# A two-layer graph kernel: two of the 96 gathered tiles of a chunk fetched row by row on the queues of ScalarE and SyncE

**Profiler page.** The page is one execution under the profiler, slowest core; times in us unless marked ns, Lnnn a source line. Parts: engine busy times, 40 slices in busy tenths (PEclk is TensorE's granted clock), DMA queues, the critical chain, the costliest instruction groups (busy, mean ns, idle before and its releaser), DMA issues.

```text
span 5014.4 us, 43409 instructions
## 1 busy us (share of the span) xinstructions
PE 2067.4 (41%) x10559; PEld 1714.3 (34%) x10559; DVE 2555.5 (51%) x4266; ACT 252.3 (5%) x644; POOL 3052.7 (61%) x3231
## 2 busy tenths in 40 slices
PE   2344444444444444444433334333333333433434
PEld 1233333323333323333323333333333333333333
DVE  1244444444444444445455555555556556555555
ACT  0000000000000000000010000000000000000000
POOL 6266666666666666666626666666666666666664
PEclk6566666666666666666665555555555555555555
DMA  5233443333344333434425555555555555555554
GB/s 136 76 102 104 114 114 103 102 97 107 103 116 115 105 99 101 108 100 115 116 83 191 182 183 186 187 180 183 188 178 188 189 178 189 189 176 187 190 177 133
DMA packets 359060, 710.61 MB, mean 142 GB/s; under 512 B 128675, under 2 KB 215972, under 8 KB 345828
## 3 DMA queue, kind: packets, MB, share of 16 engines
q0 software_dynamic: 128960, 323.63, 23.9%
q1 hardware_dynamic: 184200, 355.51, 21.1%
q10 hardware_dynamic: 45852, 30.97, 2.0%
HBM read 682.05 MB, written 27.79 MB: 142 GB/s over the span
## 4 chain that ended last, share of the span: by engine, by line
another core or an unknown queue 37%; issue 20%; DVE 16%; DVEq 15%; PE 7%; ACT 2%; SPq 1%; DMA 1%; ACTq 0%; POOL 0%; POOLq 0%
DVEq L1616 4%; DVE psum L1607 4%; DVEq L1620 4%; DVE work L1521 4%; PE psum L710 3%; DVEq L1628 2%; DVEq L1579 1%; DVEq L1230 1%; DVE psum L1617 1%; PE psum L717 1%; ACT work L831 1%; DVEq L1228 1%; DVEq L1232 0%; ACT work L866 0%
## 5 line engine op out<-in xcount | busy, mean ns | idle before, releaser
L595 POOL DMA_INDIRECT ring<-x_table,idx_all x1584 | 1499.6, 947 | 981.9 <-issue 448.1
L1369 POOL DMA_INDIRECT ring<-kv_table,den_cols x1516 | 1432.9, 945 | 797.6 <-issue 433.3
L1404 PE MATMUL psum<-work,ring 128*128 128x42 f32 x3200 | 705.5, 419 | 429.6 <-issue 404.7
L1404 PEld LDWEIGHTS psum<-work,ring 128*128 128x128 f32 x3200 | 690.8, 332 | 457.9 <-issue 431.2
L710 PE MATMUL psum<-work 128*42 128x132 f32 x3232 | 601.3, 362 | 87.2 <-issue 64.6
L1397 PE MATMUL psum<-ring,work 126*128 126x128 bf16 x1616 | 190.6, 312 | 1053.6 <-DVE ring L1613 1012.5
L710 PEld LDWEIGHTS psum<-work 128*42 128x42 f32 x3232 | 491.8, 160 | 164.0 <-issue 75.6
L1397 PEld LDWEIGHTS psum<-ring,work 126*128 126x128 bf16 x1616 | 164.0, 145 | 1068.9 <-DVE ring L1613 1027.4
L1531 DVE TENSOR_TENSOR sumT<-sumT,psum 128x42 f32 x202 | 39.1, 194 | 839.8 <-remote 836.6
L954 DVE TENSOR_TENSOR work<-dst_pair,psum 126x1024 bf16<-126x1024 int32 x204 | 249.1, 1221 | 213.7 <-DMA dst_pair<-dst_row_dram 108.4
L1066 DVE TENSOR_TENSOR sumT<-sumT,psum 128x42 f32 x202 | 40.2, 199 | 480.6 <-PE psum L718 421.5
(11 more groups left out here) (214 smaller groups left out, 2018.7 us busy)
## 6 DMA issues: line engine op xcount, KB each, us to landing
dst_pair<-dst_row_dram SPq DMA_DIRECT2D x204, 512.0 KB
dst_pair<-dst_row_dram SPq DMA_DIRECT2D x101, 1024.0 KB
ring<-ea_dram SPq DMA_DIRECT2D x101, 1024.0 KB
ring<-x_table,idx_all POOLq DMA_INDIRECT x1584
ring<-kv_table,den_cols POOLq DMA_INDIRECT x1516
ea_pair<-ea_turned_dram SPq DMA_DIRECT2D x102, 128.0 KB
kv_table<-work ACTq DMA_DIRECT2D x16, 512.0 KB
ring<-q_table SPq DMA_DIRECT2D x202, 31.5 KB
```

What stands on the lines that cost most here:

```text
L595: pool.indirect_dma_start(x_rows[:, h * CHUNK_TILES + t, :], None, k["x_table"], bass.IndirectOffsetOnAxis(idx[h][:, t:t + 1], 0))\
L1369: pool.indirect_dma_start(kv[p % BUFS][:, t, :], None, k["kv_table"][0:NODES + WIN, :], bass.IndirectOffsetOnAxis(index[:, tile:tile + 1], ...
L1404: last = pe.matmul(sum_ps[u], message[e][:, u * GROUP + t, :], onehot[e][:, u * GROUP + t, :], start=t == 0, stop=t == GROUP - 1)
```

**Old kernel.**

| what | value |
|---|---|
| median of 3 runs | 5023.56 us (5013.69 to 5024.22) |
| profiled execution, its own time | 5016.28 us |
| its span in the trace | 5014.4 us |
| GpSimd (POOL) busy | 3052.7 us, 61% |
| VectorE (DVE) busy | 2555.5 us, 51% |
| TensorE (PE) busy | 2067.4 us, 41% |
| ScalarE (ACT) busy | 252.3 us, 5% |
| L1369, the gathers of the second layer by the table of all indices | x1516, 1432.9 us, 945 ns each |
| stretch 3500 to 4500 us: granted clock, DMA share | 0.50, 0.57 |

**Computes.**

```python
q = (x @ Wq.T).reshape(n, N_HEADS, HEAD_DIM)
k = (x @ Wk.T).reshape(n, N_HEADS, HEAD_DIM)
v = (x @ Wv.T).reshape(n, N_HEADS, HEAD_DIM)
q_i = q[dst]
k_j = k[src]
v_j = v[src]
w = w_ij.reshape(-1, N_HEADS, HEAD_DIM)
alpha = jnp.sum(q_i * w * k_j, axis=-1) / jnp.sqrt(jnp.float32(HEAD_DIM))
alpha = alpha * cutoff
msgs = alpha[..., None] * v_j
out = jax.ops.segment_sum(msgs, dst, num_segments=n)
...
x = _layernorm(x + _L1_gnn_ref(x, edge_attr_128, edge_index, edge_weight1, ...), axis=-1)
```

**Patch.** In each chunk but the last, the last tile (number 95, in the sixth pair) is no longer gathered by GpSimd: ScalarE reads the 128 indices into registers, 32 at a time, and starts 128 DMAs of one row each into a buffer of its own, then copies the tile into the pair's buffer. In each chunk but the first, tile 47 (in the third pair) is fetched the same way by SyncE, 11 rows behind the query loads and 11 behind the edge attributes of each pair, into another buffer, from which ScalarE copies it. VectorE waits for these copies in those two pairs. The indices are loaded once at the start of the layer, and SyncE waits there for its own.

```diff
+SIDE_CHUNKS = CHUNKS - 1
+SIDE_TILE = CHUNK_TILES - 1
+SIDE_PARTS = 4
+SYNC_TILE = SIDE_TILE // 2
...
+    side_idx, sync_idx = (den_cols[0:1, GROUPS1 * GROUP + i * SIDE_CHUNKS * P:GROUPS1 * GROUP + (i + 1) * SIDE_CHUNKS * P].bitcast(I32)
+                          for i in range(2))
...
+    side = k["ahead"][:, 0:2 * FEAT]
+    SIDE_ROWS = P // SIDE_PARTS
+    side_idx_in = S("side_idx_in")
+    side_in = [S(f"side_in{i}") for i in range(SIDE_PARTS)]
+    side_copied = S("side_copied")
+    sync_side = k["back"][:, 0:2 * FEAT]
+    sync_idx_in = S("sync_idx_in")
+    sync_in = [S(f"sync_in{i}") for i in range(SIDE_PARTS)]
+    sync_copied = S("sync_copied")
...
+        def fetch_rows(c, first_row):
+            rows = min(ROWS_A_TURN, P - first_row)
+            sp.reg_load(row_regs[:rows], k["sync_idx"][0:1, bass.DynSlice(c * P + first_row, rows)])
+            for u in range(rows):
+                t = first_row + u
+                row = sp.snap(row_regs[u], min_val=0, max_val=NODES - 1)
+                sp.dma_start(sync_side[t:t + 1, :], k["kv_table"][bass.DynSlice(row, 1), :])\
+                  .then_inc(sync_in[t // SIDE_ROWS], 16)
+
+        def rows_due(c, i, half, older, newer):
+            if i < 2 and older:
+                fetch_rows(c - 1, (2 * (CHUNK_PAIRS - 2 + i) + half) * ROWS_A_TURN)
+            if i >= 2 and newer:
+                if i == 2 and half == 0:
+                    wait_here(sp, sync_copied, sp.snap(sync_done) + 1, sp_gate)
+                fetch_rows(c, (2 * (i - 2) + half) * ROWS_A_TURN)
...
+                rows_due(c, i, 0, older, newer)
                 sp.wait_ge(q_used, turn)
                 sp.dma_start(by_group(w[e]), k["ea"][bass.DynSlice(first_group, 2), :, :].rearrange("g p n -> p g n"))\
                   .then_inc(w_in[e], 16)
                 sp.reg_add(due, due, 1)
+                rows_due(c, i, 1, older, newer)
+                if i == 1 and older:
+                    sp.reg_add(sync_done, sync_done, 1)
...
         wait_here(sp, msg_made, MSG_CREDIT, sp_gate)
         sp.dma_start(idx, k["src_tile"]).then_inc(idx_in, 16)
+        sp.dma_start(k["sync_idx"], k["sync_src"]).then_inc(sync_idx_in, 16)
+        sp.sem_inc(sync_copied, 1)
+        sp.wait_ge(sync_idx_in, 16)
         sp.wait_ge(k["first_over"], 1)
         with sp.Fori(0, passes) as r:
 
             wait_here(sp, msg_made, sp.snap(due) + (MSG_CREDIT - 1), sp_gate)
             wait_here(sp, base_moved, r + 1, sp_gate)
-            with sp.Fori(0, CHUNKS - 1) as c:
-                chunk(c, CHUNK_PAIRS)
-            chunk(CHUNKS - 1, TAIL_PAIRS)
+            chunk(0, CHUNK_PAIRS, newer=True)
+            with sp.Fori(1, CHUNKS - 1) as c:
+                chunk(c, CHUNK_PAIRS, older=True, newer=True)
+            chunk(CHUNKS - 1, TAIL_PAIRS, older=True)
...
-                if tile >= TILES:
+                if tile >= TILES or (tile % CHUNK_TILES == SIDE_TILE and tile < SIDE_CHUNKS * CHUNK_TILES):
+                    continue
+                if tile % CHUNK_TILES == SYNC_TILE and tile >= CHUNK_TILES:
                     continue
                 if tile == CHUNK_TILES:
                     pool.wait_ge(idx_in, 16)
...
+        act.dma_start(k["side_idx"], k["side_src"]).then_inc(side_idx_in, 16)
...
+        def fetch_side(c):
+            wait_here(act, side_copied, act.snap(side_done) + 1, act_gate)
+            for t in range(P):
+                if t % SIDE_ROWS == 0:
+                    act.reg_load(row_regs, k["side_idx"][0:1, bass.DynSlice(c * P + t, SIDE_ROWS)])
+                row = act.snap(row_regs[t % SIDE_ROWS], min_val=0, max_val=NODES - 1)
+                act.dma_start(side[t:t + 1, :], k["kv_table"][bass.DynSlice(row, 1), :]).then_inc(side_in[t // SIDE_ROWS], 16)
+
+        def copy_side(c):
+            wait_here(act, msg_made, act.snap(done) + (c * CHUNK_PAIRS + CHUNK_PAIRS), act_gate)
+            for i in range(SIDE_PARTS):
+                wait_here(act, side_in[i], act.snap(side_done) * (16 * SIDE_ROWS) + 16 * SIDE_ROWS, act_gate)
+            act.activation(kv[(CHUNK_PAIRS - 1) % BUFS][:, PAIR_TILES - 1, :], side, ACT.Copy).then_inc(side_copied, 1)
+            act.reg_add(side_done, side_done, 1)
+
+        def copy_sync_side(c):
+            wait_here(act, msg_made, act.snap(done) + c * CHUNK_PAIRS + BUFS, act_gate)
+            for i in range(SIDE_PARTS):
+                wait_here(act, sync_in[i], act.snap(sync_done) * (16 * SIDE_ROWS) + 16 * SIDE_ROWS, act_gate)
+            act.activation(kv[SIDE_BUF][:, PAIR_TILES - 1, :], sync_side, ACT.Copy).then_inc(sync_copied, 1)
+            act.reg_add(sync_done, sync_done, 1)
+
+        act.sem_inc(side_copied, 1)
+        act.wait_ge(side_idx_in, 16)
         with act.Fori(0, passes) as r:
-            with act.Fori(0, CHUNKS - 1) as s:
+            fetch_side(0)
+            copy_side(0)
+            with act.Fori(0, CHUNKS - 2) as s:
+                copy_sync_side(s + 1)
                 finish(s, s * CHUNK_PAIRS + CHUNK_PAIRS)
+                fetch_side(s + 1)
+                copy_side(s + 1)
+            copy_sync_side(CHUNKS - 1)
+            finish(CHUNKS - 2, (CHUNKS - 1) * CHUNK_PAIRS)
...
-                dve.wait_ge(kv_in[buf], 16 * PAIR_TILES * ((long_uses if buf == 0 else short_uses) + i // BUFS + 1))
+                if buf == SIDE_BUF:
+                    by_sync = i + 1 == BUFS and not first_chunk
+                    by_side = i + 1 == CHUNK_PAIRS
+                    dve.wait_ge(kv_in[buf], side_rows + 16 * (PAIR_TILES * (i // BUFS + 1) - by_side - (not first_chunk)))
+                    if by_sync:
+                        wait_here(dve, sync_copied, dve.snap(sync_due) + 2, dve_gate)
+                    if by_side:
+                        wait_here(dve, side_copied, dve.snap(side_due) + 2, dve_gate)
+                else:
+                    dve.wait_ge(kv_in[buf], 16 * PAIR_TILES * ((long_uses if buf == 0 else short_uses) + i // BUFS + 1))
                 dve.wait_ge(q_spread, turn)
...
+            dve.reg_add(side_rows_due, side_rows_due, 16 * (PAIR_TILES * ((pairs + BUFS - 1 - SIDE_BUF) // BUFS) - (not last_chunk) - (not first_chunk)))
+            if not first_chunk:
+                dve.reg_add(sync_due, sync_due, 1)
+            if not last_chunk:
+                dve.reg_add(side_due, side_due, 1)
...
+        "side_src": src_p.reshape(TILES0, P)[SIDE_TILE::CHUNK_TILES][:SIDE_CHUNKS].reshape(1, -1),
+        "sync_src": src_p.reshape(TILES0, P)[SYNC_TILE::CHUNK_TILES][1:].reshape(1, -1),
```

More of the change, by code:

```diff
@@ L97, in wait_here, with program @@
     eng.sem_inc(gate, 1)
-def program(nc, xT, xpad, src_idx0, src_tile, dst_tile, dst_row, dst_runs, base_rep, last_rep, base_row,
+def program(nc, xT, xpad, src_idx0, src_tile, side_src, sync_src, dst_tile, dst_row, dst_runs, base_rep, last_rep, base_row,
             ea_turned, ea, ew, w_linT, w_lin, att, w_edge, att_edge, wqkvT, rows, fin_row, ident, iota, node_of, own_tile, sel, sel_heads, fold,
@@ L333, in program @@
         x_table=x_table, ai_table=ai_table, q_table=q_table, kv_table=kv_table, xpad=xpad,
-        ai_out=ai_out, src_idx0=src_idx0, src_tile=src_tile, dst_row=dst_row, dst_runs=dst_runs, ea_turned=ea_turned,
+        ai_out=ai_out, src_idx0=src_idx0, src_tile=src_tile, side_src=side_src, sync_src=sync_src, dst_row=dst_row, dst_runs=dst_runs, ea_turned=ea_turned,
         ea=ea, ew=ew, x1_table=x1_table, fin_sb=fin_sb, rows_sb=rows_sb, w_sb=w_sb, out=out, ident_sb=ident_sb, iota_sb=iota_sb,
@@ L338, in program @@
         rhs0=rhs0, raw_rows=raw_rows, raw_in=raw_in, prologue_over=prologue_over, ahead=ahead, back=back, score=score,
-        we_att=we_att, ring=ring, idx0=idx0, idx_all=idx_all, idx0_in=idx0_in, idx1=idx1, work=work, dst_all=dst_all, dst_pair=dst_pair, psum=psum, bank=bank, wide=wide)
+        we_att=we_att, ring=ring, idx0=idx0, idx_all=idx_all, idx0_in=idx0_in, idx1=idx1, side_idx=side_idx, sync_idx=sync_idx, work=work, dst_all=dst_all, dst_pair=dst_pair, psum=psum, bank=bank, wide=wide)
     first = layer0(nc, S, sb, shared)
@@ L1313, in layer1 @@
     MSG_CREDIT = BUFS
+    SIDE_BUF = (CHUNK_PAIRS - 1) % BUFS
+    ROWS_A_TURN = -(-P // (2 * CHUNK_PAIRS))
+    assert SYNC_TILE == BUFS * PAIR_TILES - 1
+    assert SIDE_BUF == BUFS - 1 and SIDE_TILE == CHUNK_PAIRS * PAIR_TILES - 1 and TAIL_PAIRS < CHUNK_PAIRS
     def on_sync(sp):
@@ L1319, in on_sync, with chunk @@
         regs = [sp.alloc_register(f"sp_base1{u}") for u in range(CHUNK_GROUPS)]
-        def chunk(c, pairs):
+        sync_done = counter(sp, "sp_side1")
+        row_regs = [sp.alloc_register(f"sp_row1{u}") for u in range(ROWS_A_TURN)]
+        def fetch_rows(c, first_row):
[13 more added lines that the diff above has]
+                fetch_rows(c, (2 * (i - 2) + half) * ROWS_A_TURN)
+        def chunk(c, pairs, older=False, newer=False):
             sp.reg_load(regs[:2 * pairs], k["base_sb"][0:1, bass.DynSlice(CHUNK_GROUPS * c, 2 * pairs)])
@@ L1458, in on_scalar @@
```

(8 more changed lines are left out.)

**Forecast.** The prediction took a loop of TensorE's sums and VectorE's 8.9 us chain to bound each 23.6 us pair. Its terms 0 - 0 + 3 gave about +3 us, so 5026 us, 8 times in 10 between 5008 and 5085.

**Effect.** Run time went up by 12.1%.

| what | before | after |
|---|---|---|
| median | 5015.09 us (5010.46 to 5024.22, 8 runs) | 5624.11 us (5607.05 to 5643.27, 8 runs) |
| ratio to before | | 1.1213, 95% interval 1.1193 to 1.1234 |
| span of the profiled execution | 5014.4 us | 5618.4 us |
| first message of the second layer (start in the trace) | 2651 us | 2651 us |
| six pairs (a chunk) of the second layer, median | 141.4 us | 179.7 us |

The whole loss is in the second layer: from the first message to the last full one it takes 2940.8 us in place of 2337.1 us, 603.7 us more, and the span grew by 604.0 us. The granted clock did not change, and the DMA engines are less busy than before. (Chunk times are the median time from one message of VectorE to the sixth behind it, taken from the starts in the trace.)

The account below looks back on a forecast made before the run.

Parts of the forecast that it names:

- No change: Whole kernel: predicted 5026 us, with chance 0.61 of staying within 0.2% of the time before.
- The price of a row: Row loads on SyncE and ScalarE: estimated 0.1 to 0.4 us each; a query load takes 1.06 us for 126 rows.
- the other side: Whole kernel: slower than before, given chance 0.26; faster by over 0.2% was given 0.13.
- The room: ScalarE, each chunk: waits 125 us, about 90 us before VectorE needs its 128 rows, which fit at up to 0.7 us each.
- SyncE's part: SyncE, free 11.6 us behind query loads and some 8 us behind edge attributes: 11 rows fit at up to 0.7 us each.
- The strongest way to the other side: SyncE: rows at 1.06 us plus old loads make 27.8 us a pair, 4.2 us more in about 96 pairs; some 5430 us.
- outside the loop: Second layer: TensorE and VectorE make the 23.6 us pair without GpSimd, so taking 40 us of gathers off it gains nothing.
- the 3.9 us that GpSimd waits in each pair: GpSimd, 13th tile of a pair: waits for the sums in 96 of 101 pairs; expected to grow to 5.2 us.
- the 14.7 us from the start of the sums to VectorE's add: TensorE, second layer: needs from 3600.09 until about 3614.7 us for the sums, though the modelled records end at 3607.
- The start of the layer: SyncE at the layer's start: waits for its indices behind the large table of indices, estimated at 3 us.

**Why the prediction was wrong.**

No change (5026 us) was forecast and 5624.11 us measured. These are its steps, each with what the traces and runs show.

**The price of a row was mis-sized: this is the step that cost 600 us.** A row, fetched by its own DMA, was taken to cost its queue 0.1 to 0.4 us, and held against room for 0.7 us a row. It was 0.40 us on a free queue, and 1.00 us on average: 128 rows of ScalarE took 128 us. The gap is in how the nearest case, two query loads in 2.12 us, was read. The price was laid to their 126 rows. But the single instructions of these loads in the trace of the kernel before are these (count: shortest, median, longest in ns):

```profile
L1333 SPq MOVE ring<-q_table x202: 2/14/720, 2613.5 to 4947.8; - x101
L1333 SPq DMA_DIRECT2D ring<-q_table x202: 2/12/1141, 2614.0 to 4947.8; - x101
...
L1332 SPq FUSED_REGOPS  x202: 3/344/1052, 2613.5 to 4947.1; - x101
```

A move of a register that takes 720 ns, and a register addition with a median of 344 ns, can't be the price of rows: the queue itself was crawling, by up to 0.7 us a register instruction. A row of the change is three such instructions. So the chance should have gone to the other side.

**The main cause, shown:** while GpSimd runs gathers without a break, the queues of ScalarE and SyncE crawl, each instruction by itself, and the change puts some 384 instructions a tile on each (VectorE's moves and register instructions show nothing of it: none of 942 lasts 0.6 us). ScalarE's block of 128 rows is 127.8 us (median) in the changed kernel, 74.1 us with the row loop untouched and half of GpSimd's gathers left out, and 60.2 us with one instruction a row and all of the DMAs. In that last kernel the loss is gone (4970.86 us against 4977.06 us). With the rows of the change the copy of the tile comes late, VectorE waits for it, and a chunk grows from 141.4 to 179.7 us. The Trainium skill, DMA: Bandwidth & Descriptors, section Issuing engines are not separate DMA queues, calls the time to start a DMA on a sequencer usually small relative to the DMA itself; for this stream of 1 KB rows the trace doesn't agree: starting 128 of them took 128 us, and only 4.2 us more passed until the last one had landed (the issue ends at 4234.56 us, the copy begins at 4238.75).

**The room was counted too large, and as if it were idle time.** ScalarE waits 125 us a chunk, and about 90 us of it were taken as free. ScalarE's work is a ring, though: copy, end of chunk and normalization 47.9 us, then the rows, then the copy again, which the sixth pair needs. 47.9 + 128.05 us of rows + 4.2 us to the next copy = 180.2 us, the new length of a chunk. In 41.5 of the 47.9 us ScalarE waits for SyncE's rows and for VectorE, which waits for ScalarE's copy in its turn: idle time, and yet not free. With these parts as they are, rows of 0.7 us would have made 142 us, an estimate, and no slack beside the 141.4 us of before. With ScalarE's tile alone the ring is 167.8 us and the kernel 5394.69 us against 4977.06 us (ratio 1.0842, 1.0824 to 1.086); VectorE then waits 42 us for the copy in each sixth pair.

**SyncE's part was looked for in the right place, at the wrong price.** Rows behind the query loads and behind the edge attributes were to fit into gaps of 11.6 and 8 us. Eleven rows behind the queries take 13.8 us (median; over 19.6 us in the slowest twentieth), and those behind the edge attributes 4.6 us (over 19.2 us in the slowest twentieth). What comes late by it are the next pair's queries: 765.8 us of VectorE's waits. SyncE's tile alone makes 5253.91 us against 4977.06 us (ratio 1.0551, 1.0534 to 1.0569). The two halves cost 26.4 and 18.1 us a chunk by themselves and 38.3 us together. In the first four rounds of ScalarE's copy the chain that ended last runs through SyncE's queue, in the last ten through ScalarE's ring. What SyncE's rows add to ScalarE's tile there is seen in the ring: its rows take 128.05 us and not 122.1, the last one lands 4.2 us and not 1.1 after the issue, and the rest takes 47.9 us and not 44.4. The strongest way to the other side had been put down as such rows on SyncE at 1.06 us, 5430 us. The measured rows were near that (1.00 us on ScalarE; on SyncE some 1.3 us behind the queries and 0.4 us behind the edge attributes), but ScalarE's ring was not seen.

**GpSimd was said to stand outside the loop; it is in it.** The forecast took the 3.9 us that GpSimd waits in each pair as proof of slack, and the 14.7 us from the start of the sums to VectorE's add as TensorE's time. The modelled end of the matmuls (3607.14 in the pair that it read) had been waved away. The changed kernel has pairs in which GpSimd stands idle while the sums run:

```profile
4070.25 7.05 PE L1453 MATMUL psum<-work,ring 128*128 128x42 f32 x32 [4.32 <-DVE ring L1726]
...
4077.46 0.20 DVE L1618 TENSOR_TENSOR sumT<-sumT,psum 128x42 f32 x1 [2.85 <-PE psum L1453]
...
4078.14 0.95 POOL L1418 DMA_INDIRECT ring<-kv_table,den_cols  x1 [31.05 <-PE psum L1453]
```

The last gather has ended at 4047.09, and the add comes 7.2 us after the start of the sums; so it does in all 12 pairs in which GpSimd had been idle for over 4 us and VectorE waited for the sums. TensorE needs 7.2 us, then, and not 14.7. In the kernel before, where GpSimd gathers meanwhile, the add comes 3.2 us after the end of the last gather ahead of the pause (median of 91 pairs): the release is late as long as GpSimd gathers. With 14 gathers a pair in place of 16 the kernel before takes 20.8 us a pair and not 23.5, and 4757.1 us against 5046.19 us; then the add comes 11.85 us after the start of the sums. GpSimd's pair is 16 x 1.25 + 3.5 us of pause = 23.5 us. So the 32 gathers were worth about 40 us, not nothing: with four DMAs of 32 rows in place of a tile's 128, 4932.88 us against 4977.06 us.

**The start of the layer** was put at +3 us; the first message starts at 2651 us in both traces, so the term is 0.

**What stays open.** What the gathers share with the queues of ScalarE and SyncE, and with the release after the sums, is not shown, nor whether it is their instructions or their transfers that slow them. The Trainium skill, Perfetto Trace Analysis, section DMA Instruction — HWDGE (DVE, Sync), says that a DMA instruction of these queues is profiled with its wait for the lock of a shared descriptor generator; by that rule the DMA instructions alone would be long, and the trace agrees in part only, since 301 moves and 284 register instructions of ScalarE's row loop lasted 0.6 to 1.5 us beside 286 DMAs. Whether register instructions would crawl with no DMAs in the stream is open too: the kernel with four DMAs of 32 rows a tile has no register instructions between them. The kernels with fixed rows, with four DMAs a tile, with 14 gathers a pair and with half of the gathers were timed once each, so small differences between them mean little.

**What to carry to other kernels.**

A short instruction that takes far longer than its work (a register move of 0.7 us) is a sign that its queue is being held up; before work is moved to that queue, its price has to be read from those instructions, per instruction, in the stretch where it will run. An engine that waits a constant few microseconds each round isn't thereby off the path: look whether the release follows the end of its own work, best in a round where the supposed cause was early. And a queue with idle time may be part of a ring: count the round (47.9 + rows + 4.2 us), with the waits in it that depend on the queue's own last result, and not the idle share.

**What the runs showed of the hardware.**

- While gathers run without a break, instructions of ScalarE's and SyncE's queues come to begin 0.70 or 1.40 us apart, moves and register instructions included. In the changed kernel none of ScalarE's 1001 moves and register instructions in the first 4 us of a run of gathers lasted 0.6 us or more, 15% did from 4 to 10 us and 81% from 12 us on, and none of 1732 did later than 4 us after the start of the run's last gather. On SyncE it was 3%, 22%, 78% and none. VectorE's show none at any time (942).
- Starting a 1 KB row by a register index costs 0.40 us on ScalarE and 0.42 us on SyncE on a free queue (register instruction, move, DMA); from a fixed address about 0.30 us.
- Where gathers run beside the sums, what releases VectorE comes 2.8 to 3.4 us (in most pairs of the kernel before and of the one with 14 gathers) after GpSimd's last gather ahead of its pause, though the sums had begun 11.85 us before in one kernel and 14.7 us in another. Where GpSimd is idle it comes 7.2 us after the start of the sums.
